# Context values behind each y2 transposition, and y3's first transpositions ahead of the MLP's last two pairs

## What was changed

In each batch, the context's value products, which stood in one piece between the context's keys and y2T of chunk 0, are now made one behind y2T of chunk 0 and one behind y2T of chunk 1; VectorE's copies of them move behind the matching `low_parts`. The transpositions y3T of chunk 0 are made before the first of the last two pairs, not between them. On VectorE the scaling that y3T of chunk 0 reads moves from behind the eight `hidden_low` steps of chunk 1 to behind the fourth, and `low_parts` of y3T goes ahead of `add_pair`. The numbering of the bank uses follows. Every product, copy and transposition is still made, and the number of them is the same.

```diff
 def middle(more):
-    own = [(("mlp", 1, 0), 1), (("y3T", 0), KC), (("mlp", 1, 1), 1), (("xq", 0), KC)]
+    own = [(("y3T", 0), KC), (("mlp", 1, 0), 1), (("mlp", 1, 1), 1), (("xq", 0), KC)]
...
 def stages(more):
-    ... + [("ctx", 2 * KC)]
-            + chunks("y2T", KC) + [(("mlp", 0), TPC // 2)] + middle(more)
+    ... + [("ctx", KC)]
+            + [(("y2T", 0), KC), (("ctx_v", 0), 1), (("y2T", 1), KC), (("ctx_v", 1), 1)] + [(("mlp", 0), TPC // 2)] + middle(more)
...
 VectorE:
-                for kt in range(2):
-                    u = FIRST["ctx"] + KC + kt
+                def context_values(kt):
+                    u = FIRST["ctx_v", kt]
                     dve.wait_ge(d_full, u + 1)
                     nc.vector.tensor_copy(heads_of(v2[:])[:, kt, :, 0:D], by_head(psd[:, u % ND, 0:C])).then_inc(v2_ready, 1)
...
                 low_parts(dve, FIRST["y2T", 0], group("y2T", 0), actT, 0)
+                context_values(0)
                 norm_scale(dve, NORMS["y2", 1], res, tok, 1)
                 hidden_low(0)
                 low_parts(dve, FIRST["y2T", 1], group("y2T", 1), actT, 1)
+                context_values(1)
...
-                hidden_low(1)
+                hidden_low(1, range(FC // 2))
                 norm_scale(dve, NORMS["y3", 0], res, tok, 0)
+                hidden_low(1, range(FC // 2, FC))
...
+                low_parts(dve, FIRST["y3T", 0], group("y3T", 0), actT, 0)
                 add_pair(dve, FIRST["mlp", 1, 0], 1, 0)
-                low_parts(dve, FIRST["y3T", 0], group("y3T", 0), actT, 0)
...
 TensorE:
                 for c in range(NCH):
                     pe.wait_ge(ln_done, NORMS["y2", c] + 1)
                     turn(pe, FIRST["y2T", c], tok, c)
+                    context_values(c)
...
+                pe.wait_ge(ln_done, NORMS["y3", 0] + 1)
+                turn(pe, FIRST["y3T", 0], tok, 0)
                 pe.wait_ge(hidT_ready, NCH * FC)
                 down_pair(FIRST["mlp", 1, 0], 0)
-                pe.wait_ge(ln_done, NORMS["y3", 0] + 1)
-                turn(pe, FIRST["y3T", 0], tok, 0)
                 down_pair(FIRST["mlp", 1, 1], 1)
```

More of the change, by code:

```diff
@@ L218, in stages @@
 def stages(more):
-    return ([("attn", banks(SELF))] + chunks("oT", KC) + chunks("proj", TPC // 2) + [("ctx", 2 * KC)]
-            + chunks("y2T", KC) + [(("mlp", 0), TPC // 2)] + middle(more)
+    return ([("attn", banks(SELF))] + chunks("oT", KC) + chunks("proj", TPC // 2) + [("ctx", KC)]
+            + [(("y2T", 0), KC), (("ctx_v", 0), 1), (("y2T", 1), KC), (("ctx_v", 1), 1)] + [(("mlp", 0), TPC // 2)] + middle(more)
             + [("xattn", banks(CROSS))] + chunks("xoT", KC) + chunks("xproj", TPC // 2) + chunks("y4T", KC) + [("gate", 1), ("rank", 1)])
@@ L1208, in _, with hidden_low @@
                     dve.sem_inc(d_free, 1)
-                def hidden_low(c):
-                    for f in range(FC):
+                def hidden_low(c, fs=range(FC)):
+                    for f in fs:
                         n = c * FC + f
@@ L1414, in _, with context_values @@
                     last.then_inc(d_full, 1)
[L1415 to L1423, removed]
+                def context_values(kt):
+                    bank = claim(pe, FIRST["ctx_v", kt])
+                    for k in range(KC):
+                        if kt == 0:
+                            last = nc.tensor.matmul(bank[:, 0:C], ctx_s[:, k, 0:P], xwv_s[:, k, :], start=k == 0, stop=k == KC - 1)
+                        else:
+                            for r in range(Q4):
+                                last = nc.tensor.matmul(bank[r * QW:(r + 1) * QW, 0:C], ctx_s[:, k, P:S2W], xwv_s[:, k, :],
+                                                        start=k == 0, stop=k == KC - 1)
+                    last.then_inc(d_full, 1)
                 def down_pair(u, n):
```

## What the kernel has to compute

```python
def block(x, ctx_1024):
    x = x + (gpt := _layernorm(x) + attention(ln(_layernorm(x))))          # self-attention, causal
    #       + new_gelu(ln(.) @ w_fc.T + b_fc) @ w_mlp_proj.T + b_mlp_proj    # MLP, 256 -> 1024 -> 256
    q = _layernorm(x) @ Wq.T                 # cross-attention: queries of the tokens,
    k, v = ctx_1024 @ Wk.T, ctx_1024 @ Wv.T  # keys and values of the context
    x = x + softmax(q @ k.T / 4 + mask) @ v @ Wo.T
    x = x + mixture_of_experts(_layernorm(x))
```

## Where the time went without the edit

| what | value |
|---|---|
| median of 3 executions | 1916.7 us (1915.48 to 1916.73) |
| the profiled execution, its own time | 1915.54 us |
| its span in the trace | 1913.8 us |
| TensorE (PE) busy | 1578.0 us, 82% of the span |
| VectorE (DVE) busy | 1169.8 us, 61% |
| ScalarE (ACT) busy | 805.3 us, 42% |
| GpSimd (POOL) busy | 589.2 us, 31% |
| granted TensorE clock, mean | 0.897 |

### Profiler output for the unedited kernel

One profiled execution on the slowest core, in us unless ns is written; L12 is line 12 of the kernel. 1 busy time (PEld: TensorE's weight loads), 2 busy tenths in 40 slices (PEclk: granted clock), 3 DMA queues, 4 the chain that ended last, 5 costly groups with the idle time before them and its releaser, 6 DMA issues. The chain is left out here.

```text
span 1913.8 us, 33011 instructions
## 1 busy us (share of the span) xinstructions
PE 1578.0 (82%) x10699; PEld 1006.6 (53%) x10700; DVE 1169.8 (61%) x2882; ACT 805.3 (42%) x1600; POOL 589.2 (31%) x690
## 2 busy tenths in 40 slices
PE   4699897978998879699888797998869619999992
PEld 3243486443435854434367534444754408888881
DVE  6776465547754654588456437783445457878772
ACT  3266443333665335146643340665423433333330
POOL 4111045110112442001134410101420056787784
PEclk9699998987999989789899896999988859999996
DMA  5532115222512052253021513333224243434336
GB/s 200 93 50 63 34 27 150 65 75 40 66 45 45 17 163 59 72 65 58 24 55 31 159 40 93 45 56 101 51 63 138 78 107 49 67 62 64 61 65 115
DMA packets 113506, 139.35 MB, mean 73 GB/s; under 512 B 40212, under 2 KB 93356, under 8 KB 110788
## 3 DMA queue, kind: packets, MB, share of 16 engines
q1 hardware_dynamic: 87684, 84.67, 20.4%
q0 software_dynamic: 25680, 52.86, 12.7%
HBM read 89.97 MB, written 54.13 MB: 75 GB/s over the span
## 5 line engine op out<-in xcount | busy, mean ns | idle before, releaser
L1040 ACT ACTIVATE probs<-psa 128x512 f32<-128x512 f32 (+3 forms) x928 | 427.9, 516 | 396.3 <-PE psa L1394 237.5
L1181 DVE TENSOR_REDUCE negp<-psd 128x1 f32<-128x512 f32 (+3 forms) x768 | 384.3, 551 | 127.5 <-PE psd L1385 96.1
L1383 PE MATMUL psd<-ks,qs 96*128 96x512 bf16 (+3 forms) x768 | 267.4, 362 | 38.8 <-PEq L414 17.9
L1391 PE MATMUL psa<-qs,ks 98*128 98x512 bf16 (+3 forms) x768 | 252.1, 343 | 17.0 <-DMA qs<-mrow 11.3
L1330 PE MATMUL psv<-probs,v 128*32 128x512 f32 (+4 forms) x2048 | 237.0, 537 | 0.0
L854 POOL CAST mpiece<-negp 128x16 bf16<-128x16 f32 (+1 forms) x48 | 9.6, 200 | 615.4 <-DVE negp L1166 339.3
L1383 PEld LDWEIGHTS psd<-ks,qs 96*128 96x128 bf16 x768 | 76.9, 100 | 211.5 <-DVE negp L1181 136.1
L1186 DVE TENSOR_REDUCE negp<-psd 128x2 f32<-128x308 f32 x256 | 113.0, 474 | 84.9 <-PE psd L1495 83.0
L1391 PEld LDWEIGHTS psa<-qs,ks 98*128 98x128 bf16 x768 | 75.8, 100 | 89.8 <-ACT probs L1040 36.4
L1385 PE MATMUL psd<-hide_q,identb 128*128 128x128 bf16 x512 | 120.3, 238 | 0.0
L1493 PE MATMUL psd<-xhide_q,identb 128*128 128x308 bf16 x256 | 85.9, 340 | 33.0 <-DVE rest L546 22.1
(11 more groups left out here) (279 smaller groups left out, 3853.2 us busy)
## 6 DMA issues: line engine op xcount, KB each, us to landing
qs<-xq_pieces SPq DMA_DIRECT2D x192, 64.0 KB, 3.1
ks<-qk_pieces SPq DMA_DIRECT2D x78, 128.0 KB, 4.2
qs<-qk_pieces SPq DMA_DIRECT2D x156, 64.0 KB, 5.7
qk_pieces<-piece POOLq DMA_DIRECT2D x24, 384.0 KB, 4.1
w_raw<-w SPq DMA_DIRECT2D x16, 512.0 KB, 5.1
xq_pieces<-piece POOLq DMA_DIRECT2D x16, 384.0 KB, 3.2
moe_second_sum<-moe_tokens SPq DMA_DIRECT2D x33, 128.0 KB, 2.6
y<-x SPq DMA_DIRECT2D x4, 1024.0 KB, 5.7
```

The costliest lines, as they stand in the source:

```text
L1040: nc.scalar.activation(probs[:, n % PR, off:], psa[:, n % NA, off:], ACT.Exp, scale=D ** -0.5).then_inc(exp_done, 1)
L1181: nc.vector.tensor_reduce(negp[:, slot_, a // CH, at:at + 1], psd[:, u % ND, 0:b - a], AX.X, ALU.max, negate=True).then_inc(d_free, 1)
L1383: last = nc.tensor.matmul(bank[:, 0:bnd - a], qs[0:KS, i // TPC, h, i % TPC * P:(i % TPC + 1) * P], ks[0:KS, h, a:bnd], start=True, stop=n ...
L1391: last = nc.tensor.matmul(bank[:, off:], ks[0:KSM, h, j * P:(j + 1) * P], qs[0:KSM, c, h, off:], start=True, stop=not diag)
```

## On the chip

The edit saved 0.73% of the run time.

The changed kernel took 1904.05 us, the median of five runs (1901.55 to 1909.78); the kernel before, timed beside it, took 1916.73 us (1915.48 to 1926.19). The ratio is 0.9927 with a 95% interval of 0.9902 to 0.9952, or 9 to 19 us less. Timed again in another session it took 1903.97 us against 1916.74 us, ratio 0.9940 (0.9919 to 0.9960). It is faster, and by more than the 7.2 us that were forecast.

The account below looks back on a forecast made before the run. TensorE was taken to set the pace, standing still only where it waits for VectorE. Terms of 4.2 + 1.2 + 2 = 7.4 us gave a forecast of 1909.5 us, range 1902 to 1915.5.

Parts of the forecast that it names:

- y3's transpositions: Eight y3T transpositions, 1.04 us, move from between the last two pairs into TensorE's 2.15 us wait: 4.2 us in four batches.
- context values, apart from the clock: y2T of chunk 0 starts when its scaling ends; hidden layer 0.9 us earlier, net 0.3 us, 1.2 us in four batches.
- clock, all places together: Granted clock 0.50 behind the 2.15 us wait, costing about 2 us in three batches, partly goes; 2 us net of new gap.
- The bank that the first down product needs: Chunk 1: first down product claims the bank that low_parts of y2T frees, costing about 0.6 us.
- The new gap as a place for a new drop: TensorE's new gap from 230.2 to 233.2, about 3 us, ahead of y2T of chunk 0 may bring the clock drop there.
- The slower outcome: New gap halves the clock over y2T and hidden-layer start, 1.5 us per batch; VectorE absorbs the shift: about 1921 us; slower 0.08.
- the old drop: Granted clock of 0.50 for some 4 us behind the 2.15 us wait; the slower outcome has it stay.

## Review

### Why the prediction was right, and where two terms were too small

The changed kernel was forecast at 1909.5 us, 7.2 us less than before, and measured at 1904.05 us, 12.7 us less, inside the range of 1902 to 1915.5 but near its lower end. (The three terms of the sum, 4.2, 1.2 and 2 us, make 7.4 and so 1909.3 us; the forecast has 0.2 us more.) The main cause is that waits of TensorE for VectorE are filled with work it had to do anyway, and that filling the one ahead of the MLP's last two pairs, 2.15 us before and 1.28 us now, keeps its granted clock at full speed behind it. The two traces show 13.5 us less between the context keys and the cross-attention, a second trace of the changed kernel 12.7 us. Split by the starts of TensorE's instructions, in us over four batches, they are:

| term | forecast | first trace | second trace |
|---|---|---|---|
| y3's transpositions | 4.2 | 4.1 | 4.1 |
| context values, apart from the clock | 1.2 | 4.2 | 4.2 |
| clock, all places together | 2 | 5.2 | 4.4 |

- **The transpositions of y3, forecast at 4.2 us: right.** Their 1.03 us moved out of the way in each of four batches and into the wait for the last low part of the hidden layer. That wait fell from 2.15 to 1.28 us, and the last two pairs still start on it. VectorE's scaling in the midst of the low parts did no harm: from the hidden layer of chunk 1 to the pairs it is 13.48 us before and after.
- **The context values, forecast at 1.2 us net: the term of the sum that was mis-sized most.** From the context keys to the hidden layer it was forecast 0.9 us shorter and is 1.23 us shorter where no drop of the clock falls in it (6.90 us for 8.13). The bank that the first down product needs did become the thing waited for, as foreseen, but that cost 0.17 us a batch and not 0.6. That makes 1.06 us a batch and 4.2 us in four, where 0.3 and 1.2 were forecast. Most of the difference has its source on VectorE. The last `hidT_lo` of chunk 0 had taken 1.22 us in the kernel before, where GpSimd worked on the context keys' pieces. It now takes 0.69 us and ends before that work begins, and `low_parts` starts right behind it. The drop of the clock behind the new gap, which the table counts under the clock, then takes 0.71 us of the 1.06 away in each batch where it falls. What is left, 0.35 us a batch, is near the forecast 0.3, but by another route: that nearness is luck.
- **The clock, forecast at 2 us net: mis-sized too.** Behind the 2.15 us wait the granted clock had been 0.50 in the first three batches. With the wait partly filled it is 1.00 in all of them, in both traces of the changed kernel. The stretch from the last two pairs to the queries fell from 14.1 to 11.6 us, 2.5 us each, of which 1.5 us is the clock and not the 2 us that the prediction priced: 4.4 us in three batches. The prediction expected the drop to go in "some" batches only. The cause was shown by itself: the kernel before, with eight needless transpositions in that wait and nothing moved, had the clock at 1.00 and the stretch at 12.65 us, 1.5 us less, though TensorE had more to do. With the y3 part of the change alone the stretch was 11.62 us and the kernel took 0.9943 of the time before (0.9918 to 0.9967).
- **The new gap as a place for a new drop: right.** TensorE now idles 2.93 us ahead of y2T of chunk 0, and behind it the clock fell to about 0.5 in three of four batches of the first trace and in four of four of the second. y2T to hidden layer then takes 3.2 to 3.4 us, where it takes 2.66 us at full clock: 1.9 us given back in the first trace and 2.7 us in the second, and 0.2 us in the hidden layer behind it. Against that stands a drop that the trace before had in its fourth batch in both the context products and the first down pairs (1.4 and 1.5 us). At the first down pairs the kernels with the value products in one piece show it in 4 of 12 batches, those with the value products split up in none of 20. Why it left is not shown, and the prediction did not have it.
- **The slower outcome, the new gap halving the clock in every batch: half of it came.** The gap did so in most batches, but at some 0.7 us each rather than 1.5, and the old drop did not stay.

What is not explained: with the value products split up and nothing else changed the stretches fell by 4.5 us in all, while the time fell by 6.5 to 13 us. That excess stays open.

The overlap of VectorE and GpSimd in the kernel before, and the step ahead of it on VectorE:

```profile
248.58 0.69 DVE L1214 TENSOR_TENSOR hidT_lo<-hid,hidT_hi 128x512 fp32r<-128x512 f32 x1 [0.71 <-ACT hidT_hi L1072]
249.97 1.22 DVE L1214 TENSOR_TENSOR hidT_lo<-hid,hidT_hi 128x512 fp32r<-128x512 f32 x1 [0.69 <-ACT hidT_hi L1072]
```

```profile
250.14 1.38 POOL L554 TENSOR_TENSOR piece<-rest,piece 128x154 bf16<-128x154 f32 x2
```

In the trace before, the 4 of 64 such steps that overlap this work of GpSimd take 1.21 or 1.22 us and the other 60 take 0.69 us; in both traces of the changed kernel none overlaps it and all take 0.68 or 0.69 us. The Trainium skill, page "SBUF — State Buffer", section "Who interferes with whom", says that a VectorE instruction with two inputs in SBUF contends with a GpSimd instruction that reads SBUF. The lines agree: both run at once, and 1.22 us stand where the same operation takes 0.69 us without that overlap.

On the clock, the rows come first: 0.50 behind a wait of 2.15 us, 1.00 behind the same wait cut to 1.28 us. The Trainium skill, page "TensorE: Matmul & The Clock Gate", section "What's actually happening", puts it as "the default state is throttled, and activity releases the throttle", with two states of 1.2 and 2.4 GHz. By that rule needless work in a wait should help as useful work does, and the kernel before with eight needless transpositions agrees.

### What to carry to other kernels

Price a wait of the engine that sets the pace twice: by its length, and by the granted clock of the stretch behind it. Here 1 us of work moved into a 2.15 us wait gave 2.5 us in each of three batches, and 1 us in the fourth, where the clock had not fallen. Moving work out of one wait into another opens a gap at the old place, whose clock has to be looked at too: there 2 us of needless transpositions in a gap of 2.93 us kept the clock at 1.00 behind it in all eight batches traced, and the kernel took 1896.40 us instead of 1903.97, of which 2.4 us are traced to the stretches around the gap. Where single runs of a kernel differ by 10 us, compare stretches of the traces between fixed instructions and time the same kernel twice before a few microseconds are put down to a cause.

### What the runs showed of the hardware

- A drop does not follow from the length of the wait in front alone. Behind 1.81 us of waiting (y2T of chunk 1) the clock stayed at 1.00 in three batches of the trace before and fell to 0.52 in the fourth; behind 2.15 us it fell in the first three batches and not in the fourth. The wait of 1.81 us and the stretch behind it in the fourth batch:

```profile
1364.82 0.39 PE L506 MATMUL psd<-wml_hi,hidT_lo 128*128 128x256 f32 x1 [1.81 <-DVE hidT_lo L1214]
```

```profile
1366.00:1368.00 2.00, 2.00 (x12) 2.00 (x11) 0.00 (x0) 0.00 (x0) 0.00 (x0) 0.52 0.31 118
```

- Needless work made kernels faster: 0.9947 (0.9924 to 0.9970) with eight transpositions per batch in the kernel before, and 0.9902 (0.9877 to 0.9927) for the changed kernel with sixteen more, where the changed kernel itself stood at 0.9940. In each case the traces account for only a part of the gain.
- The wait for the last pieces of the next batch's queries and keys, ahead of the cross-attention, comes in two lengths, 6.9 to 8.0 us and 3.8 to 4.8 us, in the same kernel from batch to batch of the first three. Only the first batch of the kernels with the filled gap lay between, at 5.6 and 5.8 us.
